# Counting edges in destination ranges of 21 nodes for 256 edges

## What was changed

The destination range is taken for each half chunk of 256 edges: 21 nodes (`CW`), 24 cells with alignment, 12 pairs, 300 keys. Each half of a chunk has its own range start. The key comparisons write 300 columns in place of 550, and the window comparison 21 nodes for each tile in place of 39. Each tile now needs one matmul of 300 columns in place of two of 275, so four in a chunk; the two halves go to a bank each. ScalarE copies 600 values for each chunk in place of 550. GpSimd makes two additions of 150 words in place of one of 275, and VectorE two degree additions of 21 in place of one of 39; each waits for the one before it, as their columns may overlap. Ahead of the stage the range starts, ends and passes are found for half chunks as well; counting has its own number of passes, and the other stages keep theirs of 39 nodes. Some temporary tiles now share memory.

```diff
@@ -36,7 +36,9 @@
 CHUNK = TPC * P
 SLOTS = 4
 WIN = 39
-CWIN = 44
+CW = 21
+CWIN = 24
+PAD = 44
 DENSE_MAX = 120
 LAG = 3
 EPS = 1e-5
@@ -64,8 +66,9 @@
     STEPS = 3
     PAIRS = CWIN // 2
     KEYS = BLOCKS * PAIRS
-    HALF = KEYS // 2
-    assert KEYS == 2 * HALF and HALF <= CHUNK and COLS % 4 == 0 and CWIN % 4 == 0 and CWIN >= WIN + 3
+    HT = TPC // 2
+    MAXCOUNT = -(-(NODES + 1) // CW)
+    assert KEYS <= CHUNK and COLS % 4 == 0 and CWIN % 4 == 0 and CWIN >= CW + 3 and PAD >= max(CWIN, WIN)
     SRC_ON_DVE = 2
     ROUNDS = QCOLS // SPLIT
     LAYER_STEP = -(-(ROUNDS - 1) // LAYERS)
...
-        win_word = sb("win_word", [P, CHUNKS], I32)
+        win_word = sb("win_word", [P, 2, CHUNKS], I32)
         win_row_i = sb("win_row_i", [P, CHUNKS], I32)
-        win_shift = sb("win_shift", [P, CHUNKS])
+        win_shift = sb("win_shift", [P, 2, CHUNKS])
...
-        win_onehot = left[:, 0:TPC * WIN].bitcast(BF16).rearrange(
+        win_onehot = left[:, 0:TPC * CW].bitcast(BF16).rearrange(
             "p (s t w) -> p s t w", s=2, t=TPC)
...
-        sum_words = h_nm[:, BLOCKS - 5:BLOCKS, :].rearrange("p b f -> p (b f)").bitcast(I32)[:, 0:KEYS].rearrange(
-            "p (s b w) -> p s b w", s=2, b=BLOCKS)
-        sum_pairs = h_nm[:, BLOCKS - 5:BLOCKS, :].rearrange("p b f -> p (b f)").bitcast(U16)[:, 0:2 * KEYS].rearrange(
+        sum_words = h_nm[:, BLOCKS - 5:BLOCKS, :].rearrange("p b f -> p (b f)").bitcast(I32)[:, 0:2 * KEYS].rearrange(
+            "p (s h b w) -> p s h b w", s=2, h=2, b=BLOCKS)
+        sum_pairs = h_nm[:, BLOCKS - 5:BLOCKS, :].rearrange("p b f -> p (b f)").bitcast(U16)[:, 0:4 * KEYS].rearrange(
...
@@ -606,11 +627,13 @@
                 dve.tensor_copy(dst_f[:, :], dst_sb[:, :])
                 dve.tensor_copy(dst_rows_s[:, :], dst_rows[:, :]).then_inc(keys_ready, 1)
 
-                dve.tensor_reduce(lo_hi[:, 0:1], dst_rows[:, :], AX.X, ALU.min)
-                link(dve.tensor_reduce(lo_hi[:, 1:2], dst_rows[:, :], AX.X, ALU.max))
+                halves = dst_rows[:, :].rearrange("c (h e) -> c h e", h=2)
+                dve.tensor_reduce(lo_hi[:, 0:2], halves, AX.X, ALU.min)
+                link(dve.tensor_reduce(lo_hi[:, 2:4], halves, AX.X, ALU.max))
                 dve.wait_ge(pool_done, 10)
-                dve.tensor_scalar(diag[:, 0, :], ident[0:CHUNKS, 0:CHUNKS], lo_hi[:, 0:1], None, ALU.mult)
-                dve.tensor_scalar(diag[:, 1, :], ident[0:CHUNKS, 0:CHUNKS], lo_hi[:, 1:2], None, ALU.mult).then_inc(onehot_ready, 1)
+                for v in range(4):
+                    ins = dve.tensor_scalar(diag[:, v, :], ident[0:CHUNKS, 0:CHUNKS], lo_hi[:, v:v + 1], None, ALU.mult)
+                ins.then_inc(onehot_ready, 1)
...
                 dve.wait_ge(pe_done, 1)
-                link(dve.tensor_copy(lo_all[:, :], bank[7][:, 0:CHUNKS]))
-                link(dve.tensor_tensor(span[:, :], bank[7][:, CHUNKS:2 * CHUNKS], lo_all[:, :], ALU.subtract))
+                lo_flat = lo_half[:, :, :].rearrange("p h c -> p (h c)")
+                hi0, hi1 = bank[7][:, 2 * CHUNKS:3 * CHUNKS], bank[7][:, 3 * CHUNKS:4 * CHUNKS]
+                link(dve.tensor_copy(lo_flat, bank[7][:, 0:2 * CHUNKS]))
+                link(dve.tensor_tensor(span[:, :], bank[7][:, 2 * CHUNKS:4 * CHUNKS], lo_flat, ALU.subtract))
+                link(dve.tensor_reduce(span_max[:, :], span[:, :], AX.X, ALU.max))
+                link(dve.tensor_scalar(count_over[:, :], count_steps[:, :], span_max[:, 0:1], None, ALU.is_le))
+                link(dve.tensor_reduce(pass_f[:, :], count_over[:, :], AX.X, ALU.add))
+                link(dve.tensor_copy(count_pass_i[:, :], pass_f[:, :]))
+                link(dve.tensor_tensor(lo_all[:, :], lo_half[:, 0, :], lo_half[:, 1, :], ALU.min))
+                dve.tensor_tensor(span[:, 0:CHUNKS], hi0, lo_all[:, :], ALU.subtract)
+                link(dve.tensor_tensor(span[:, CHUNKS:2 * CHUNKS], hi1, lo_all[:, :], ALU.subtract))
                 link(dve.tensor_reduce(span_max[:, :], span[:, :], AX.X, ALU.max))
                 link(dve.tensor_scalar(over[:, :], steps_f[:, :], span_max[:, 0:1], None, ALU.is_le))
                 link(dve.tensor_reduce(pass_f[:, :], over[:, :], AX.X, ALU.add))
...
+        count_passes = nc.values_load(count_pass_i[0:1, 0:1], min_val=1, max_val=MAXCOUNT)
...
@@ -788,15 +820,23 @@
 
         def count_windows(dve, link):
 
-
-            dve.tensor_scalar(win_word[:, :], win_lo_i[:, :], 2, None, ALU.logical_shift_right)
-            link(dve.tensor_scalar(low_bits[:, :], win_lo_i[:, :], 3, None, ALU.bitwise_and))
-            key_ct = key[:, :].rearrange("p (c t) -> p c t", t=TPC)
-            link(dve.tensor_copy(win_shift[:, :], low_bits[:, :]))
-            link(dve.tensor_tensor(key_ct, rel[:, :].rearrange("p (c t) -> p c t", t=TPC),
-                                   win_shift[:, :].unsqueeze(2).to_broadcast([P, CHUNKS, TPC]), ALU.add))
+            by_half = "p (c h t) -> p h c t"
+            rel_h = rel[:, :].rearrange(by_half, h=2, t=HT)
+            key_h = key[:, :].rearrange(by_half, h=2, t=HT)
+            spread_to = [P, CHUNKS, HT]
+            link(dve.tensor_scalar(count_lo[:, :, :], lo_half[:, :, :], pass_off[:, 0:1], float(NODES), ALU.add, ALU.min))
+            link(dve.tensor_copy(count_lo_i[:, :, :], count_lo[:, :, :]))
+            for h in range(2):
+                dve.tensor_tensor(rel_h[:, h, :, :], dst_f[:, :].rearrange(by_half, h=2, t=HT)[:, h, :, :],
+                                  count_lo[:, h, :].unsqueeze(2).to_broadcast(spread_to), ALU.subtract)
+            link(dve.tensor_scalar(pass_off[:, :], pass_off[:, :], float(CW), None, ALU.add))
+            dve.tensor_scalar(win_word[:, :, :], count_lo_i[:, :, :], 2, None, ALU.logical_shift_right)
+            link(dve.tensor_scalar(low_bits[:, :, :], count_lo_i[:, :, :], 3, None, ALU.bitwise_and))
+            link(dve.tensor_copy(win_shift[:, :, :], low_bits[:, :, :]))
+            dve.tensor_tensor(key_h[:, 0, :, :], rel_h[:, 0, :, :], win_shift[:, 0, :].unsqueeze(2).to_broadcast(spread_to), ALU.add)
+            link(dve.tensor_tensor(key_h[:, 1, :, :], rel_h[:, 1, :, :], win_shift[:, 1, :].unsqueeze(2).to_broadcast(spread_to), ALU.add))
             dve.tensor_scalar(inside[:, 0, :], rel[:, :], 0.0, None, ALU.is_ge)
-            dve.tensor_scalar(inside[:, 1, :], rel[:, :], float(WIN), None, ALU.is_lt)
+            dve.tensor_scalar(inside[:, 1, :], rel[:, :], float(CW), None, ALU.is_lt)
             link(dve.tensor_copy(place_i[:, :], key[:, :]))
             dve.tensor_tensor(inside[:, 0, :], inside[:, 0, :], inside[:, 1, :], ALU.mult)
             link(dve.tensor_scalar(odd_i[:, :], place_i[:, :], 1, None, ALU.bitwise_and))
@@ -812,7 +852,8 @@
 
         def count_engines(block):
 
-            sums = [bank_all[:, 0:2, 0:HALF], bank_all[:, 2:4, 0:HALF]]
+            sums = [bank_all[:, 0:2, 0:KEYS], bank_all[:, 2:4, 0:KEYS]]
+            apart = P // 2
             degs = [bank[6], bank[7]]
 
             @block.vector
@@ -828,17 +869,18 @@
                             dve.tensor_scalar(src_onehot[:, k % 2, t, :], key_iota[:, 0:P], src_place[:, at], None, ALU.is_equal)
                     dve.tensor_tensor(
                         win_onehot[:, k % 2, :, :],
-                        rel[:, bass.ds(c * TPC, TPC)].unsqueeze(2).to_broadcast([P, TPC, WIN]),
-                        win_iota[:, :].unsqueeze(1).to_broadcast([P, TPC, WIN]),
+                        rel[:, bass.ds(c * TPC, TPC)].unsqueeze(2).to_broadcast([P, TPC, CW]),
+                        win_iota[:, 0:CW].unsqueeze(1).to_broadcast([P, TPC, CW]),
                         ALU.is_equal).then_inc(keys_ready, 1)
 
                 def add_degrees(i, k):
                     c = i * SLOTS + k
-                    at = dve.value_load(win_lo_i[0:1, bass.ds(c, 1)], min_val=0, max_val=NODES)
+                    ats = [dve.value_load(count_lo_i[0:1, h, bass.ds(c, 1)], min_val=0, max_val=NODES) for h in range(2)]
                     dve.wait_ge(degrees_counted, c + 1)
-                    dve.wait_ge(degrees_added, c + 2)
-                    w = deg[:, bass.ds(at, WIN)]
-                    dve.tensor_tensor(w, w, degs[k % 2][:, 0:WIN], ALU.add).then_inc(degrees_added, 1)
+                    for h, at in enumerate(ats):
+                        dve.wait_ge(degrees_added, c * 2 + h + 4)
+                        w = deg[:, bass.ds(at, CW)]
+                        dve.tensor_tensor(w, w, degs[k % 2][:, h * apart:h * apart + CW], ALU.add).then_inc(degrees_added, 1)
 
                 prepare(0, 0)
                 with dve.Fori(0, ITERS - 1) as i:
@@ -854,25 +896,25 @@
             def _(pe):
 
                 pe.sem_inc(counted, 2)
-                pe.sem_inc(degrees_added, 2)
+                pe.sem_inc(degrees_added, 4)
                 pe.sem_inc(sums_copied, 2)
-                pe.sem_inc(window_added, 2)
+                pe.sem_inc(window_added, 4)
```

(90 more changed lines are left out.)

## The computation

```python
def gcn_layer(x, W, b, src, dst, num_nodes):
    h = x @ W
    deg = jnp.zeros((num_nodes,), dtype=h.dtype).at[dst].add(1.0) + 1.0
    dinv = jax.lax.rsqrt(deg)
    coef = dinv[src] * dinv[dst]
    msg = h[src] * coef[:, None]
    agg = jnp.zeros_like(h).at[dst].add(msg)
    agg = agg + h * (dinv * dinv)[:, None]
    return agg + b

h = jnp.maximum(_layernorm(x, axis=-1), 0.0)
x = x + gcn(h, edge_index, ...)            # gcn_layer three times, relu between them
h = jnp.maximum(_layernorm(x, axis=-1), 0.0)
return x + message_passing(h, edge_attr_32, ..., edge_index)   # three steps
```

## Baseline

| | us |
|---|---|
| Median of 3 runs (2383.3 to 2393.5) | 2385.99 |
| Profiled execution, own time | 2393.84 |
| Its span in the trace | 2392.2 |

### Profiler output for the unedited kernel

One profiled execution on the slowest core, in us unless ns is written; L12 is line 12 of the kernel. 1 busy time (PEld: TensorE's weight loads), 2 busy tenths in 40 slices (PEclk: granted clock), 3 DMA queues, 4 the chain that ended last, 5 costly groups with the idle time before them and its releaser, 6 DMA issues. The chain is left out here.

```text
span 2392.2 us, 45564 instructions
## 1 busy us (share of the span) xinstructions
PE 1893.8 (79%) x11104; PEld 1435.4 (60%) x11140; DVE 1138.9 (48%) x3594; ACT 740.6 (31%) x1405; POOL 1402.9 (59%) x1437
## 2 busy tenths in 40 slices
PE   1566579898966888788885888888886879988987
PEld 1333355454544677677674777777764667767776
DVE  6999943333343344444442344444443344444443
ACT  5766634444442122222221122222221111111111
POOL 0333323232306777777773777777773777777774
PEclk9988989898987888987986788888786687787776
DMA  2000024242415545554542455555452455555542
GB/s 58 0 0 0 0 71 106 71 105 66 110 47 137 126 124 131 136 130 121 135 123 74 123 130 130 130 131 129 125 135 61 128 125 125 125 125 124 125 125 59
DMA packets 234042, 240.75 MB, mean 101 GB/s; under 512 B 77906, under 2 KB 199068, under 8 KB 233988
## 3 DMA queue, kind: packets, MB, share of 16 engines
q1 hardware_dynamic: 194052, 158.25, 24.9%
q0 software_dynamic: 39936, 81.87, 15.0%
HBM read 202.31 MB, written 37.66 MB: 100 GB/s over the span
## 5 line engine op out<-in xcount | busy, mean ns | idle before, releaser
L1455 POOL DMA_INDIRECT shared<-src_table,idx x1248 | 1186.2, 950 | 449.3 <-issue 340.5
L1504 ACT ACTIVATE shared<-bank,b_col 128x512 f32<-128x512 f32 x312 | 214.3, 687 | 888.5 <-PE bank L1595 885.6
L1595 PE MATMUL bank<-ident,shared 128*128 128x128 f32 x1248 | 287.7, 326 | 207.0 <-DMA shared<-src_table,idx 205.3
L1614 PEld LDWEIGHTS bank<-shared 128*128 128x128 f32 x2496 | 410.3, 248 | 27.7 <-issue 13.6
L1604 PE MATMUL bank<-w,shared 128*128 128x128 f32 x2496 | 426.1, 326 | 0.0
L1614 PE MATMUL bank<-shared 128*128 128x39 f32 x2496 | 404.3, 324 | 19.7 <-DVE shared L1330 13.7
L1595 PEld LDWEIGHTS bank<-ident,shared 128*128 128x128 f32 x1248 | 193.9, 164 | 357.1 <-DMA shared<-src_table,idx 279.3
L1604 PEld LDWEIGHTS bank<-w,shared 128*128 128x128 f32 x2496 | 388.3, 237 | 0.0
L1330 DVE TENSOR_TENSOR shared<-bank,b_neg 128x512 f32<-128x512 f32 x312 | 215.2, 690 | 244.1 <-PE bank L1604 242.4
L1055 PE MATMUL bank<-h_nm,wide 128*128 128x512 bf16 (+1 forms) x1458 | 294.8, 361 | 7.0 <-ACT h_nm L967 5.5
L1588 PE MATMUL bank<-shared,w1c_pair 96*128 96x512 bf16 x624 | 227.4, 452 | 37.0 <-DMA shared<-edge_table 37.0
(11 more groups left out here) (205 smaller groups left out, 1895.0 us busy)
## 6 DMA issues: line engine op xcount, KB each, us to landing
shared<-edge_table SPq DMA_DIRECT2D x312, 192.0 KB
shared<-dst_short SPq DMA_DIRECT2D x312, 117.0 KB
shared<-src_table,idx POOLq DMA_INDIRECT x1248, 2.5
edge_table<-x_nm SPq DMA_DIRECT2D x120, 128.0 KB, 2.4
shared<-dst_table SPq DMA_DIRECT2D x312, 29.2 KB
x_nm<-in_edge_q SPq DMA_DIRECT2D x15, 512.0 KB, 3.6
edge_table<-x_nm SPq DMA_DIRECT2D x120, 64.0 KB, 1.9
dst_table<-shared SPq DMA_DIRECT2D x47, 96.0 KB
```

The costliest lines, as they stand in the source:

```text
L1455: pool.indirect_dma_start(out=rows[:, j, :], out_offset=None, in_=src_old, in_offset=bass.IndirectOffsetOnAxis(ap=idx[:, j:j + 1].bitcast( ...
L1504: act.activation(r1[:, k % 2, :], z[k % 2][:, :], ACT.Relu, bias=b1_col[:, 0:1]).then_inc(relu1_done, 1)
L1595: ins = pe.matmul(z[k % 2][:, t * P:(t + 1) * P], rows[:, k * TPC + t, :], ident[:, :], start=False, stop=(t == TPC - 1), is_transpose=True)
L1614: ins = pe.matmul(acc[k % 2][:, 0:WIN], r2[:, k, t * P:(t + 1) * P], onehot[:, k, t, :], start=(t == 0), stop=(t == TPC - 1))
```

## Expected

VectorE was taken to bound the counting stage. Net -0.28 us and +0.10 us of holding gave -0.18 us a chunk, -19 us over 104 chunks; with about 3 us of start work, -16 us: 2370 us, range 2345 to 2392.

## On the chip

New time over old: 1.0317, so slower.

| kernel | median, us | counting stage, us | a chunk, us |
|---|---|---|---|
| before | 2389.1 (2383.3 to 2393.5, 4 runs) | 241.8 | 2.35 |
| after | 2464.73 (2460.09 to 2466.86, 4 runs) | 320.9 | 3.12 |

The change makes the kernel slower: the ratio is 1.0317, 95% interval 1.0295 to 1.0339, or 75.6 us. The stage is taken from the start of the first degree addition to that of the last (58.8 to 300.6 us before, 59.3 to 380.2 us after). A chunk is 200 us divided by the number of chunks between 80 and 280 us (85 before, 64 after). The stage grew by 79.1 us, so the whole loss lies in it. The first counting comparison starts at 56.18 us where it was 54.97 us; so the work ahead of the stage costs 1.2 us.

A forecast was written before the change was run, and what follows sets the result against it.

The forecast's parts named there:

- the second addition costs 0.22 us: VectorE, each chunk of the counting stage: a second degree addition adds near 0.18 us, say 0.22 with its wait for the first.
- four key comparisons would give 0.43 us: VectorE, counting stage: four key comparisons lose 250 of 550 columns, saving 0.11 us each, 0.43 us a chunk.
- The window comparison: VectorE, counting stage: 84 elements in place of 156 save some 0.07 us a chunk.
- two GpSimd additions would hold VectorE for 0.10 us more: Counting stage: GpSimd's 0.82 us addition becomes two, together near 1.0 us, holding VectorE 0.10 us longer a chunk.
- the strongest way to a slower kernel: Counting stage: GpSimd's additions and waits hold VectorE 0.3 us more a chunk; with start work, 2391 us; slower given 0.11.
- ScalarE and TensorE have slack: Counting stage: ScalarE copying 600 columns for 550 and TensorE running four matmuls for eight both have slack.
- The work ahead of the stage: Ahead of the counting stage: extra range and start operations cost about 3 us.
- one pass of 21 nodes: Counting: 256 edges on 17 a node average 15 nodes, so one pass of 21 was expected.

## Review

### Why the prediction was wrong

**The main cause.** A second degree addition needs a second range start in a register. On VectorE that load takes 0.30 us, with the register steps and the assertion behind it about 0.7 us, and all of it is time of the sequencer that feeds the engine. The sequencer handles one thing after another, and with two loads and the second addition its own work for a chunk of 512 edges became longer than the engine's: a chunk went from 2.35 to 3.12 us, with VectorE idle for 0.8 us of it ahead of the additions, and the counting stage from 241.8 to 320.9 us. With the second load alone taken away the stage was 245.3 us: 75.6 of the 79.1 us are gone. The same load alone, put into the kernel before, cost 37.7 us.

**That the second addition costs 0.22 us.** The forecast priced it at its busy time and a wait, and this is the step that failed. The busy time was near (0.18 us each; the pair spans 0.49 us), and the wait between them cost about 0.16 us a chunk (stage 304.3 us without it). The register load wasn't counted at all, since one load was already there and cost nothing visible. It was hidden because the sequencer ran 0.67 to 1.68 us ahead of VectorE and needed near 2.1 us a chunk against the engine's 2.35 us (an estimate: with one unused load added to the kernel before, a chunk took 2.70 us, and the two loads started 0.63 us apart). The margin of some 0.3 us was less than one load. The trace before has the row from which this could have been asked: the load is listed there, 0.30 us with 0.19 us of register steps behind it, on the line that reads the range start (L837) and under the sequencer's name (DVEq). The Trainium skill, Advanced Engine Details and Errata, section Sequencer Loop, has the sequencer push an engine's instructions into a queue while other instructions are read. By that rule a load costs nothing as long as the queue is not empty, and the traces agree: the addition at 163.2 us of the kernel before had its register steps done at 162.3 us, while in the changed kernel they were done only 0.05 us ahead of each chunk's first addition.

**That four key comparisons would give 0.43 us.** Taken from the difference between a 550-column and a 128-column comparison, which are not the same operation: the first reads two scalars and multiplies as well. Neighbours start 0.34 us apart at 550 columns and 0.27 us apart at 300, so the four give near 0.27 us. The sign was right, but the measured saving is over a third less than forecast. The window comparison gave the 0.07 us that it was priced at (0.306 us before, 0.236 us after).

**That two GpSimd additions would hold VectorE for 0.10 us more, or, as the strongest way to a slower kernel, for 0.3 us.** Not the cause here: with GpSimd adding one half only, the kernel took 2469.62 us and the stage 320.3 us. VectorE was idle behind the loads anyway, so there was little to hold. The additions themselves were priced nearly right, 0.54 us each against 1.0 us for the two. But VectorE is held once the loads are out of the way: with one range start for the degrees and one load on GpSimd, 128-column comparisons took 0.50 us on average where they take 0.24 us undisturbed. By the usual distances between the starts of its instructions, VectorE would need 1.99 us for a chunk of the kernel before and 1.73 us there; it took 2.35 and 2.25 us. So, as an estimate, GpSimd's additions held it for 0.36 and 0.52 us, 0.16 us more where the forecast had 0.10 us. The Trainium skill, SBUF — State Buffer, section Who interferes with whom, says that VectorE in its two-port modes and GpSimd take a shared pair of ports for a whole instruction, and the other blocks. The traces fit the blocking: before the change, a comparison that began within 0.03 us of a GpSimd addition of 0.77 us lasted 0.97 instead of 0.42 us. No row names the mode in which these comparisons run.

**That ScalarE and TensorE have slack.** Right for ScalarE (21.21 of 40 us busy). TensorE had slack as well (16.50 of 40 us busy), but halving its key matmuls gave it little: see the last section. GpSimd's sequencer was not looked at as a limit, and it was the next one. Its sequencer has two loads a chunk too, and with the degree part undone and all else kept, its period of 2.33 us held the kernel at 2387.7 us, level with the one before. With those two loads made one the kernel took 2373.8 us, faster than before by 0.49% (0.30 to 0.67%). So the narrower keys are worth something, 12.8 us, if neither engine has to load a second position for them.

**The work ahead of the stage, one pass of 21 nodes.** Both held: counting went once over the edges, and it began 1.2 us later, where 3 us were allowed.

### What to carry to other kernels

In a loop with addresses from data, add up the sequencer's work as well as the engine's: register loads, register steps, assertions and waits for each iteration, from the answers for the single lines, since the list of busy time leaves them out. If an instruction is split in two and each half has its own address, its price is that of a load, four times that of the addition here, and whether it is paid depends on how far the engine's work exceeds the sequencer's. Where the trace shows idle time released by an instruction of a later iteration, look at what the sequencer did in the gap; and two positions packed into one number cost one load, and on GpSimd 0.12 us of register steps and an assertion to take them apart.

### What the runs showed of the hardware

TensorE's key matmuls took nearly as long after the change as before, though half as many: 1.15 us a chunk against 1.29 us (73.5 us over 64 chunks, 110.0 us over 85). These are the timelines of one chunk, before and after (start, duration of the group, count):

```profile
163.42 1.10 PE L873 MATMUL bank<-wide,part_left 128*128 128x275 bf16 x8
```

```profile
163.05 1.16 PE L916 MATMUL bank<-wide,part_left 128*128 128x300 bf16 x4
```

Within the first group the matmuls start 0.117 us apart for 275 columns; within the second they start 0.20 us and then 0.25 us apart for 300. That is 0.43 ns a column against 0.83 ns, which are the higher and the lower of TensorE's two levels, 2.4 and 1.2 GHz. Between 80 and 280 us, 77% of the distances inside the groups of the kernel before are of the short kind and the rest are near 0.23 us; after the change all are of the long kind. The granted clock of the profile is 0.83 to 0.96 in the five stretches of 40 us before, and 1.00 in all five after, so after the change it doesn't show the lower level. Ahead of the two chunks shown TensorE had been idle for 1.33 and 1.28 us, so that wait alone doesn't tell them apart. At a chunk of 2.25 us the four still took as long each (0.45 us on average). No run here was made to find what keeps the faster rate, nor what it would be worth to this kernel.
